# The channel mean of a layer normalisation: one product on TensorE after an add on GpSimd, in place of two products

**Profiler page.** One profiled execution on the slowest core, in us unless ns is written; L12 is line 12 of the kernel. 1 busy time (PEld: TensorE's weight loads), 2 busy tenths in 40 slices (PEclk: granted clock), 3 DMA queues, 4 the chain that ended last, 5 costly groups with the idle time before them and its releaser, 6 DMA issues. The chain is left out here.

```text
span 3227.6 us, 51156 instructions
## 1 busy us (share of the span) xinstructions
PE 2722.6 (84%) x17792; PEld 1670.5 (52%) x17792; DVE 2328.2 (72%) x3457; ACT 1122.2 (35%) x1902; POOL 714.2 (22%) x908
## 2 busy tenths in 40 slices
PE   5999958999999799289999984797699589669787
PEld 3555533444444333067677762454466355446587
DVE  5555559999999778645555546897877789777655
ACT  3444334333443043234344331133033123203376
POOL 3220200000000000111021103685522468542100
PEclk9999979999999899689999997898899799889878
DMA  3323231111110277313232228644745754554499
GB/s 90 100 88 104 71 99 46 40 42 50 40 33 20 61 192 211 89 40 99 66 106 66 96 93 198 147 108 113 192 94 123 190 132 108 143 151 101 120 309 266
DMA packets 378937, 357.92 MB, mean 111 GB/s; under 512 B 118744, under 2 KB 308144, under 8 KB 378096
## 3 DMA queue, kind: packets, MB, share of 16 engines
q1 hardware_dynamic: 319312, 318.14, 37.0%
q10 hardware_dynamic: 59392, 36.74, 3.9%
HBM read 218.15 MB, written 136.58 MB: 110 GB/s over the span
## 5 line engine op out<-in xcount | busy, mean ns | idle before, releaser
L718 PE MATMUL b_V<-b_hp,b_diag 128*128 128x512 f32 x1280 | 564.6, 598 | 14.6 <-ACT b_hp L793 14.6
L1309 PE MATMUL d_m<-d_cut,d_wide 96*128 96x512 f32 (+1 forms) x1728 | 448.4, 410 | 18.2 <-DVE d_cut L1495 18.2
L1961 ACT ACTIVATE e_Pm<-e_eps 128x384 f32<-128x384 f32 x512 | 223.3, 488 | 605.4 <-PE e_eps L1873 561.3
L718 PEld LDWEIGHTS b_V<-b_hp,b_diag 128*128 128x128 f32 x1280 | 242.7, 190 | 312.2 <-issue 292.7
L1309 PEld LDWEIGHTS d_m<-d_cut,d_wide 96*128 96x128 f32 (+1 forms) x1728 | 298.6, 178 | 112.1 <-issue 18.2
L887 DVE SCALAR_TENSOR_TENSOR b_acc<-b_hp,b_wv,b_acc 128x1024 f32<-128x1024 f32 x256 | 328.2, 1282 | 7.6
L275 PE MATMUL a_m<-a_cut,a_wide 96*96 96x512 f32 x1152 | 282.7, 398 | 16.1 <-DVE a_cut L463 16.1
L1803 POOL TENSOR_TENSOR e_xw<-e_t,e_wst 128x384 f32<-128x384 f32 x252 | 231.8, 941 | 268.6 <-DMA e_t<-scr_tm 177.6
L275 PEld LDWEIGHTS a_m<-a_cut,a_wide 96*96 96x96 f32 x1152 | 184.9, 163 | 105.4 <-issue 20.8
L2082 DVE TENSOR_TENSOR e_Wm<-e_Pm 128x384 f32<-128x384 f32 x256 | 169.7, 663 | 83.8 <-PE e_yps L1903 62.0
L1891 PE MATMUL e_inps<-e_H,e_ct 64*64 64x384 f32 x1024 | 223.7, 514 | 1.4 <-DVE e_H L2074 1.4
(11 more groups left out here) (245 smaller groups left out, 4408.3 us busy)
## 6 DMA issues: line engine op xcount, KB each, us to landing
e_t<-scr_tm SPq DMA_DIRECT2D x512, 128.0 KB, 3.0
scr_tm<-d_tok SPq DMA_DIRECT2D x32, 1036.0 KB, 4.5
e_t<-scr_tm SPq DMA_DIRECT2D x512, 48.0 KB, 2.4
scr_ys<-e_acc ACTq DMA_DIRECT2D x512, 48.0 KB, 2.3
f_y<-scr_ys SPq DMA_DIRECT2D x64, 384.0 KB, 5.3
scr_xs<-a_y SPq DMA_DIRECT2D x32, 384.0 KB, 3.0
scr_zs<-a_z SPq DMA_DIRECT2D x32, 384.0 KB, 3.5
b_xs<-scr_xs SPq DMA_DIRECT2D x48, 256.0 KB, 4.5
```

Of the source, the lines that this page charges most:

```text
L718: last = pe.matmul(V[i % 2][:, q * BLK:(q + 1) * BLK], diag[:, g, m, :], window(k, col, c * CROWS + q * ROWS, ROWS), start=(m == 0), stop= ...
L1309: last = pe.matmul(m_ps[v][0:cn, :], wide[e][:, dy, v, c0:c0 + cn], cut[f][n % 2][:, v, dy:dy + BROWS, :], start=(dy == 0 and (e, f) == CU ...
L1961: last = act.activation(Pm[n % 2][:, d, :], e_ps[d][:, 0:NH * W], ACT.Exp)
```

**Old kernel.**

- time, median of 3 runs: 3223.07 us (3222.32 to 3228.9)
- profiled execution: 3229.43 us, span 3227.6 us
- first mean product to last in the third stage: 1124.5 to 1299.6 us
- 1240 to 1270 us, TensorE busy: 28.25 of 30 us, granted clock 1.00
- 1240 to 1270 us, VectorE, ScalarE, GpSimd busy: 23.50, 12.52, 0.00 us
- 1240 to 1270 us, DMA engines: busy share 0.76, 211 GB/s
- in the third stage, one `y` minus mean (one half, VectorE): 0.676 us
- the same, one of the `yn` operations (one half, VectorE): 0.745 and 0.741 us
- the same, `x1` (VectorE): 0.676 us

**Task.**

```python
y = hflat * Cs + xs * Ds[None, :, None]
y = jnp.transpose(y.reshape(Bb, D_INNER, Hh, Ww), (0, 2, 3, 1))
mu = jnp.mean(y, axis=-1, keepdims=True)
var = jnp.mean(jnp.square(y - mu), axis=-1, keepdims=True)
y = (y - mu) * lax.rsqrt(var + 1e-05) * ln_g + ln_b
y = y * jax.nn.silu(z)
return jnp.einsum('bhwd,cd->bhwc', y, Wout)
...
x = x + _L0_conv_ref(_gn(x), ...)
x = x + _L1_conv_ref(_gn(x), ...)
```

**Modification.** A step's mean takes one product of the constant matrix with a new tile `both` (96 x 512, two buffers) in place of two products with the halves of `y`. GpSimd, which had no work in this stage, writes `both` as the sum of the two halves. GpSimd now waits for the place's loads, and TensorE waits for the sum.

```diff
+        both = pair("both", [HALF, BLK])
...
+        folded = sem("folded")
...
                 def mean(s, p, r):
-                    pe.wait_ge(loaded[p], 48 * (r + 1) + START)
-                    over_channels(mean_ps[p % 2], y[p], averaged)
+                    pe.wait_ge(folded, s + 1 + START)
+                    pe.matmul(mean_ps[p % 2][0:HALF, :], lnavg[:], both[p % 2][:], start=True, stop=True).then_inc(averaged, 1)
...
+            @block.gpsimd
+            def _(pool):
+                def fold(s, p, r):
+                    pool.wait_ge(loaded[p], 48 * (r + 1) + START)
+                    pool.wait_ge(averaged, s - 1 + START)
+                    pool.tensor_tensor(both[p % 2][:], y[p][:, 0, :], y[p][:, 1, :], ADD).then_inc(folded, 1)
+
+                staggered(pool, N, WAYS, fold, nothing, nothing, nothing)
```

**Outcome.** The edit cost 1.1% of the run time.

The changed kernel takes 3264.88 us (median of 5 runs, 3258.15 to 3362.76) against 3226.75 us before (5 runs): the ratio is 1.0108, with a 95% interval of 1.0077 to 1.0139, so it is 1.1% slower, by some 35 us. Some executions are about 100 us longer at a lower granted clock: the medians count them, the ratios leave them out, and as the traced ones of the changed kernel (span 3361.0 us) and of the changed kernel with two fillers are among them, only the third stage is read from these two.

What follows compares the result with a forecast made beforehand. The prediction took a closed chain of waits through the xt load to bound the third stage: 1.25 + 0.15 - 0.86 = 0.54 us over two steps, 0.27 us a step, 8.6 us over 32 steps, giving 3231 us, range 3221 to 3243 us.

Steps and rivals of the forecast that it cites:

- closed chain over two steps: Third stage: waits from one xt load to the next set the pace, 11.34 us for two steps, 5.67 us for one.
- The rival: Third stage: if TensorE's queue sets most steps, a step falls from 5.6 to 5.1 us, kernel 3208 us; chance faster 0.12.
- VectorE's own work: Third stage: VectorE's work comes to 4.8 us a step and fits inside the chain of waits.
- slower VectorE: Third stage: VectorE may lose a little where GpSimd reads beside it; would add time, no size given.
- lower clock: Third stage: a less busy TensorE may be granted a lower clock; would add time, no size given.
- The saving: Third stage, between load and variance: two of the mean's four records go, taking 0.86 us off the two-step chain.
- The add and the handing over: Third stage, between load and mean: GpSimd's add puts 1.25 us, one more handing over between engines 0.15 us, into the chain.
- The idle time: Third stage: the 0.86 us of TensorE time saved per step becomes idle time.

**Why the prediction was wrong.**

**What held.** The pace of the third stage was set by a closed chain over two steps (the load of `xt`, the mean, the variance, the logarithm, `yn`, `x1`, the next load), not by a busy TensorE. That was right: when the mean of the old kernel waited for `y` alone, the stage fell from 172.85 to 160.45 us. The add does stand in this chain, between load and mean, and the kernel did get slower. The rival, that relieving TensorE lets the step fall from 5.6 to 5.1 us, didn't happen: the relief alone, one product with no add, gave 5.28 us a step in the traced stage, and the wait for the add took more than that back. VectorE's own work, put at 4.8 us a step, was 4.5 us in the old kernel, which changes nothing here.

**What failed.** The prediction added to the chain of two steps 1.25 us for the add and 0.15 us for handing over, and took off 0.86 us for the product: 8.6 us in all, 3231 us. The kernel took 3264.88 us, above the range that ended at 3243 us, and the stage got 37.0 us longer. The step that failed is the one that named a slower VectorE and a lower clock as things that "would add", and put nothing in the sum for either, without a reason. In the traced stage the two stand for some 22 us of the 37.

**The main cause is the wait that the add puts ahead of the mean, which costs twice: by its length in the chain, and by the clock that TensorE loses while it stands.** A kernel with one product for the mean that waited for a memset of 1.26 us, which slowed no operation on VectorE, had a stage of 208.05 us against the change's 209.90 us. Put together over the 31 steps, by what two steps take:

| | two steps, us | stage, us (whole, or what is added) |
|---|---|---|
| before | 11.15 | 172.85 |
| one product in place of two, without the add | 10.56 | -9.2 |
| a wait of about 1.5 us ahead of it, at clock 1.00 | 12.14 | +24.4 |
| the add in place of the memset, at clock 1.00 | 12.82 | +10.6 |
| the clock as it was granted | 13.54 | +11.2 |
| changed | 13.54 | 209.90 |

The middle rows at clock 1.00 take the mean of two pairs of steps with the memset (12.10 and 12.17 us) and of four in the changed kernel (12.67 to 13.12 us), so the last two shares are good to a few microseconds. Each stage time comes from one traced execution. The shares also hang on the order. With the memset and the clock as it was granted the stage was 208.05 us, which leaves 1.85 us for the add's reading; in a turn with a lowered clock the long `yn` pair was not on the chain.

- **The saving**, predicted at 0.86 us for two steps, measured 0.59 us (11.15 - 10.56). The mean then waited for the load of `xt` in nearly every step, where before it had mostly waited in every second; why 0.27 us is missing is not shown.
- **The add and the handing over**, predicted at 1.40 us, were about that size: in the changed kernel at clock 1.00 the time from the issue of the `xt` load to the mean went from 2.58 to 3.95 us, by 1.37 us. With the memset, some 0.2 us longer than the add, two steps got 1.58 us longer. Part of this is luck. The 1.25 us were scaled from the mean, 941 ns, of an operation of 384 elements whose median is 836 ns, which would have given 1.11 us; the add took 1.26 us undisturbed and up to 1.71 us beside VectorE, once 2.52. The handing over was 0.06 us (the add ended at 1248.76 and the mean began at 1248.82), and no run shows the 0.15. The saving and this wait together come to 24.4 - 9.2 = 15.2 us in the stage, where 8.6 us was predicted.
- **The slower VectorE**, left at zero. A pair of `yn` operations takes 2.42 us in place of 1.41 us when the add runs beside it. With the add run beside the old kernel and nothing waiting for it, the stage was 14.7 us longer and the kernel took 3243.13 us. In the change it is 10.6 us at clock 1.00. With two filler products ahead of the wait it is 13.1 us between the changed kernel and the one with the memset. By the Trainium skill, "SBUF — State Buffer", section "SBUF: two separate sides", VectorE with two inputs from SBUF and a GpSimd instruction that reads SBUF take turns at a shared port, each holding it for its whole instruction. The trace agrees: the pair grows by 1.0 us, most of the add's 1.26 us, and the add beside it takes 1.56 us, while the memset, which reads nothing, left the pair at 1.41 us.
- **The lower clock**, left at zero. The granted clock of the stage fell from 0.98 to 0.87, and the variance's records from 592 to 730 ns on the mean. Two products of constant data ahead of the wait, read by nobody, brought it back to 0.99 and made the stage 9.5 us shorter in the changed kernel and 20.7 us shorter in the one with the memset. In most turns of the changed kernel in which the clock fell, TensorE had stood about 3 us ahead of the mean before, in one only 1.87 us, and a stand of 2.36 us came once with a fall and once without, so that the length of one wait alone doesn't tell. The Trainium skill, "TensorE: Matmul & The Clock Gate", section "What's actually happening", says that the clock follows how busy the engine has recently been; by that rule the idle time that the change makes is a cost. The two runs with two fillers agree (0.87 to 0.99 in both); with one filler, which gave TensorE as much work in a step as before, the clock stayed at 0.89.

**The step to do otherwise.** The idle time was computed (the 0.86 us of TensorE time saved "becomes idle time") and then treated as free. In a stage bound by a chain of waits, a new wait on TensorE should carry a price for its clock, taken from the ratio of its records at either level, here 1.17 to 0.59 us a record. A new operation beside VectorE should carry one too: here up to 1.0 us for a pair of `yn` operations.

**What to carry to other kernels.**

Before moving work to another engine, look at what that work will wait for: here one semaphore counted three loads, and the add, which needs only one of them, inherited the latest. Letting the add wait for `y` alone brought the changed kernel to 0.9976 of the time before. The same edit on the old kernel, without the add, gave 0.9967, which is no worse, and its traced stage was 15.0 us shorter (160.45 against 175.46 us), so the cheap fix was in the wait and not in the product. When an engine waits a microsecond or two longer in every step, check the granted clock in that stage, and check what the operation newly run beside VectorE reads.

**What the runs showed of the hardware that was not expected.**

- Useless matmuls can pay: with two fillers a step, and the granted clock at 0.99 in place of 0.87, the kernel with the memset went from 1.0097 (1.0063 to 1.0132) to 1.0046 (1.0031 to 1.0061) of the time before. The changed kernel went from 1.0108 to 1.0068, where the intervals still overlap; its traced stage was 9.5 us shorter. One filler in the changed kernel, which left a gap of 1.5 us in every second step, did not pay: the clock stayed at 0.89 and the stage at 207.69 us.
- The sum of busy time alone doesn't tell the clock: with one product and no add TensorE was busy for 139.80 of 163.64 us, 85%, at clock 1.00 after the start; with one filler and the add it was busy for 183.45 of 207.69 us, 88%, at 0.89. Busy time is longer in itself at a lower clock, but the idle time was as much in both (23.8 and 24.2 us); in the first it came in waits of 0.2 to 1.1 us ahead of nearly every mean, in the second mostly in one of 1.5 us ahead of every second. Within the changed kernel, too, a pair of steps with waits of 2.45 and 1.70 us kept clock 1.00, and most with a single one of about 3 us did not. Why the clock fell in the one and not in the other is not shown.
- The slowed VectorE and the lowered clock partly hide each other: the memset kernel, with no slowed `yn`, got 20.7 us back by two fillers a step, and the changed kernel, with slowed ones, 9.5 us, and both ended within 2 us of each other in the stage.
